# GpSimd's order rebuilt around the gathers of a paged attention kernel, and its startup rearranged

### What does this kernel compute?

```python
q = einsum('bsd,ed->bse', x, Wq)            # 32 sequences x 32 tokens, 32 query heads of 128
k, v = the same with Wk, Wv                 # 8 key/value heads
q, k = rope(rmsnorm(q, q_norm_w), pos), rope(rmsnorm(k, k_norm_w), pos)   # pos = cache length + token
kc = k_cache[block_table]                   # 16 pages of 32 cached rows for each sequence
vc = v_cache[block_table]
scores = where(valid, q @ concat([kc, k]).T * SCALE, -1e30)
x = x + softmax(scores) @ concat([vc, v]) @ Wo.T
x = x + x @ W.T + 2.0 * lora(x, top-2 gates of 8 experts)
```

### Which lines change?

GpSimd's list in a step becomes: gather row 3, rotate block 0, one copy of all 16 index columns once the four gathers of the step have landed, gather row 0, rotate block 1, gather row 1, rotate block 2, gather row 2, table of the step after. (A block is one of the three projections of a step: keys with values, and two of queries.) Before, the copy was split in two and blocks 0 and 1 were both rotated ahead of row 0's gather. Spreading the new values into v_own moves from GpSimd (product with a row mask) to the scalar engine (four copies of 32 rows into a zeroed tile); the mean of squares moves from GpSimd to the vector engine. In the last pair of a step TensorE takes the first part of the output projection ahead of the next scores. At the start, the angles of all 8 tiles are formed at once (before: tile 0 first, the other 7 behind the third key transpose), cos comes from the same reduced angle as sin, and the first weights are split into high and low parts by halves.

```diff
 TensorE
-            proj(0, 0, (0, KC), 0)
-            proj(0, 1, (0, KC), 0)
+            for half in halves:
+                proj(0, 0, half, 0)
             turn_keys(0, 0)
+            for half in halves:
+                proj(0, 1, half, 0)
+            turn_k(0, 2)
             turn_keys(0, 1)
             turn_q(0, 0)
-            proj(0, 2, (0, KC), 0)
-            turn_k(0)
+            proj(0, 2, halves[0], 0, True)
+            score(0, 0)
+            proj(0, 2, halves[1], 0)
             turn_keys(0, 2)
-            score(0, 0)
...
+                    if p == PAIRS - 1:
+                        project_out(i, 0, (0, REP // 2), g * HALVES + WO_FIRST + 2)
                     if p + 2 < PAIRS:
                         score(i, p + 2)
...
-                    if p == PAIRS - 1:
-                        project_out(i, 0, (0, REP // 2), g * HALVES + WO_FIRST + 2)
                     weigh(i, p)
 ScalarE
+            def keep_v(i):
+                act.wait_ge(sm["raw_ready"], i * NBLK + 1)
+                act.wait_ge(sm["pv_done"], CREDIT + i * PAIRS)
+                act.nop(nofuse=True)
+                for b in range(ROWS):
+                    rows = slice(b * SEQ, (b + 1) * SEQ)
+                    kept = nc.scalar.activation(v_own[rows, b, :], v_next[rows, :], ACT.Copy)
+                kept.then_inc(sm["v_own_ready"], 1)
...
+                    if not last and p == PAIRS - 1:
+                        keep_v(i + 1)
 VectorE
+            def mean_square(i, k):
+                n = GK if k == 0 else REP
+                dve.wait_ge(sm["sq_ready"], i * NBLK + k + 1)
+                V.tensor_scalar(meansq[:, k, 0:n], sumsq[:, k, 0:n], 1.0 / D, EPS, ALU.mult, ALU.add
+                                ).then_inc(sm["ms_ready"], 1)
...
-            angles(slice(0, 1), small)
+            ang, turns = (a[:, :].rearrange("p (t n) -> p t n", t=TILES) for a in (rope_u, raw))
...
-            angles(slice(1, TILES), scores)
...
                         if p in (1, 2, 4):
                             rotate(i + 1, p // 2)
+                        if p in (1, 3, 5):
+                            mean_square(i + 1, p // 2)
 GpSimd
-            def take_indices(t, b0, b1, nth):
+            def take_indices(t, nth):
                 pool.nop(nofuse=True)
-                G.tensor_copy(step_idx[:, b0 * LC:b1 * LC], row_base[:, bass.ds(t * (ROWS * LC) + b0 * LC, (b1 - b0) * LC)]
+                G.tensor_copy(step_idx[:, :], row_base[:, bass.ds(t * (ROWS * LC), ROWS * LC)]
                               ).then_inc(sm["step_idx_ready"], 1)
...
-            def make_rstd(i, k):
...
             def rotate_sum(i, k):
...
                 G.tensor_tensor(rope_u[:, 0:w], rope_u[:, 0:w], rope_v[:, 0:w], ALU.add).then_inc(sm["sum_ready"], 1)
+                pool.wait_ge(sm["ms_ready"], nth)
+                G.tensor_tensor(rstd[:, 0:n], meansq[:, k, 0:n], minus_half[:, 0:n], ALU.pow).then_inc(sm["pow_ready"], 1)
                 pool.wait_ge(sm["sum_ready"], nth)
...
             def body(g, t, final):
...
-                keep_v(i)
-                b = ROWS - 1
-                take_indices(t, b, b + 1, 2 * i + 2)
-                gather(b, 0, LC)
...
+                b = ROWS - 1
+                pool.wait_ge(sm["pv_done"], CREDIT + i * PAIRS)
+                pool.nop(nofuse=True)
+                gather(b, 0, LC)
+                if last:
+                    return
+                rotate_sum(i + 1, 0)
...
-                for k in range(2):
-                    make_rstd(i + 1, k)
-                    rotate_sum(i + 1, k)
-                for row in range(ROWS - 1):
+                for row in range(ROWS):
                     pool.wait_ge(kv_in[row], (i + 1) * 16 * LC)
-                take_indices(tn, 0, ROWS - 1, 2 * i + 3)
+                take_indices(tn, i + 2)
                 next_values(0)
-                make_rstd(i + 1, 2)
+                rotate_sum(i + 1, 1)
+                next_values(1)
                 rotate_sum(i + 1, 2)
+                next_values(2)
                 if not (final and fixed and t == TILES - 2):
                     make_table(i + 2, (t + 2) % TILES if fixed else t + 2)
-                next_values(1)
-                next_values(2)
```

More of the change, by code:

```diff
@@ L90, in program @@
         sumsq = sb("sumsq", [P, NBLK, REP])
-        meansq = sb("meansq", [P, REP])
+        meansq = sb("meansq", [P, NBLK, REP])
         rstd = sb("rstd", [P, REP])
@@ L121, in program @@
         minus_half = sb("minus_half", [P, REP])
+        half_pi = sb("half_pi", [P, 1])
         row_i = sb("row_i", [BATCH, 1], I32)
@@ L128, in program @@
         step_idx = sb("step_idx", [P, ROWS * LC], I32)
-        row_mask = sb("row_mask", [P, ROWS])
         expert = sb("expert", [P, E_])
@@ L137, in program @@
         MISC = pb("MISC", [P, 512])
-        names = ("pos_in consts_in bt_in row_ready ident_ready iota_ready setup trig const_ready idx_ready scratch_free "
+        names = ("pos_in row_in consts_in lang_in bt_in ident_ready iota_ready setup trig const_ready idx_ready v_zero "
                  "stage0_in stage1_in w1_in w_hi_ready w_lo_ready xT_in x_hi_ready x_ready y_init y_in y_added y_stored "
@@ L231, in program @@
         w1_stage = soft[:, 0:KC * 512].rearrange("p (c n) -> p c n", c=KC)
-        small = soft[:, KC * 512:KC * 512 + 2 * (D // 2)].rearrange("p (a n) -> p a n", a=2)
         pages_i = v_own.bitcast(I32)[:, 0:2, :].rearrange("p b n -> p (b n)")
@@ L240, in next_tile, with table_parts @@
             return (g + 1, 0) if isinstance(t, int) and t == TILES - 1 else (g, t + 1)
+        def table_parts(t):
+            c, s = ((a[:, t, :] if isinstance(t, int) else a[:, bass.ds(t, 1), :].rearrange("p a n -> p (a n)"))
+                    for a in (cos, sin))
+            for z in range(2):
+                for f in range(2):
+                    cols = slice(f * 64, (f + 1) * 64)
+                    other = slice((1 - f) * 64, (2 - f) * 64)
+                    yield table[:, 2 * z, cols], c, norm_w[:, z, cols]
+                    yield table[:, 2 * z + 1, cols], s, norm_w[:, z, other]
         block = ctx.enter_context(nc.Block())
@@ L294, in _ @@
             sp.dma_start(w1_stage, wqkv[1, :, :].rearrange("p (c n) -> p c n", c=KC)).then_inc(sm["w1_in"], 16)
-            sp.wait_ge(sm["w_lo_ready"], 2)
-            load_half(0, 4)
-            load_half(0, 5)
             sp.wait_ge(sm["mask_made"], 1)
             sp.dma_start(mask_dram[:, :], y_tile.bitcast(BF16)[0:BATCH, 0:KEYS]).then_inc(sm["mask_stored"], 16)
+            for half in range(2):
+                sp.wait_ge(sm["w_lo_ready"], half + 1)
+                load_half(0, 4 + half)
             sp.wait_ge(sm["mask_stored"], 16)
@@ L309, in _ @@
             sp.wait_ge(sm["y_init"], 16)
-            sp.wait_ge(sm["trig"], 4 + ROWS)
+            sp.wait_ge(sm["trig"], 2 + ROWS)
             def body(g, t, final):
@@ L374, in _, with proj @@
             xs = lambda c: (x_hi[:, c, :], x_lo[:, c, :])
-            def proj(i, k, part, wcount):
+            def proj(i, k, part, wcount, new_keys_first=False):
                 first, n = part
@@ L381, in proj @@
                         pe.wait_ge(sm["x_ready"], i + 1)
+                    if k == NBLK - 1 and new_keys_first:
+                        pe.wait_ge(sm["kT_new_ready"], i + 1)
                     pe.wait_ge(sm["raw_ready"], i * NBLK + k)
@@ L398, in turn_keys, with turn_k @@
                 tr.then_inc(sm["kT_done"], 1)
-            def turn_k(i):
+            def turn_k(i, blocks):
                 pe.wait_ge(sm["rot_ready"], i * NBLK + 1)
-                pe.wait_ge(sm["raw_ready"], i * NBLK + NBLK)
+                pe.wait_ge(sm["raw_ready"], i * NBLK + blocks)
                 for h in range(GK):
@@ L465, in _ @@
             pe.wait_ge(sm["ident_ready"], 2)
-            proj(0, 0, (0, KC), 0)
-            proj(0, 1, (0, KC), 0)
+            halves = ((0, KC // 2), (KC // 2, KC // 2))
+            for half in halves:
+                proj(0, 0, half, 0)
             turn_keys(0, 0)
+            for half in halves:
+                proj(0, 1, half, 0)
+            turn_k(0, 2)
             turn_keys(0, 1)
             turn_q(0, 0)
-            proj(0, 2, (0, KC), 0)
-            turn_k(0)
+            proj(0, 2, halves[0], 0, True)
+            score(0, 0)
+            proj(0, 2, halves[1], 0)
             turn_keys(0, 2)
-            score(0, 0)
             turn_q(0, 1)
@@ L503, in body @@
                     if not last and p == 5:
-                        turn_k(i + 1)
+                        turn_k(i + 1, NBLK)
                     if not last and p == 6:
                         turn_q(i + 1, 1)
-                    if p == PAIRS - 1:
-                        project_out(i, 0, (0, REP // 2), g * HALVES + WO_FIRST + 2)
                     weigh(i, p)
@@ L581, in _, with sines @@
             act.dma_start(freq[:, :], inv_freq.to_broadcast([P, D // 2])).then_inc(sm["pos_in"], 16)
```

(179 more changed lines are left out.)

### What did one profiled run look like?

How to read it: one execution, slowest core, us unless ns; L and a number is a source line. 1 busy time by engine, 2 the same in 40 slices (tenths; PEclk the granted TensorE clock), 3 DMA queues, 4 the chain that set the end, 5 groups by cost and what they waited for, 6 DMA issues and landing times. The chain is left out here.

```text
span 1679.5 us, 29186 instructions
## 1 busy us (share of the span) xinstructions
PE 1383.3 (82%) x8896; PEld 1255.8 (75%) x8896; DVE 998.1 (59%) x2478; ACT 769.5 (46%) x1965; POOL 983.9 (59%) x1264
## 2 busy tenths in 40 slices
PE   3678888897878898887887888898787888888899
PEld 2577778786768787776777777787677887777887
DVE  5755656565565665556655555566666565555664
ACT  3444454444454444445444454444445444445541
POOL 5556666656665556666646666556666555665610
PEclk8799999998899999889998999999989998889999
DMA  5453343345343434435335343333535343433431
GB/s 188 146 156 121 96 129 101 107 126 163 115 148 108 130 107 132 125 91 157 125 115 170 96 125 100 107 115 126 172 116 156 105 118 120 125 96 124 120 103 51
DMA packets 73244, 207.04 MB, mean 123 GB/s; under 512 B 12177, under 2 KB 12465, under 8 KB 73009
## 3 DMA queue, kind: packets, MB, share of 16 engines
q0 software_dynamic: 40960, 134.25, 26.6%
q1 hardware_dynamic: 31392, 69.53, 13.1%
q10 hardware_dynamic: 816, 2.29, 0.4%
HBM read 195.77 MB, written 12.36 MB: 124 GB/s over the span
## 5 line engine op out<-in xcount | busy, mean ns | idle before, releaser
L1062 POOL DMA_INDIRECT kv_rows<-in_kv,step_idx x512 | 510.4, 997 | 188.6 <-issue 132.7
L815 DVE CUSTOM_DVE_ANT_0 soft<-SX,mask 128x544 f32<-128x544 f32 x256 | 185.0, 723 | 342.9 <-PE SX L181 342.4
L397 PE MATMUL KT<-ident,kv_rows 128*128 128x128 f32 x1024 | 177.7, 302 | 241.6 <-DMA kv_rows<-in_kv,step_idx 234.8
L397 PEld LDWEIGHTS KT<-ident,kv_rows 128*128 128x128 f32 x1024 | 128.8, 153 | 259.1 <-issue 236.2
L637 ACT ACTIVATE soft<-soft,min_all 128x544 f32<-128x544 f32 x256 | 191.9, 749 | 260.2 <-DVE min_all L815 257.3
L633 ACT ACTIVATE pT<-PT 128x640 f32<-128x640 f32 x256 | 178.8, 698 | 279.5 <-PE PT L438 279.4
L449 PEld LDWEIGHTS O<-pT,kv_rows 128*128 128x128 f32 x2048 | 283.4, 206 | 17.1 <-ACT pT L633 3.0
L449 PE MATMUL O<-pT,kv_rows 128*128 128x128 f32 x2048 | 290.2, 288 | 1.4 <-ACT pT L633 1.4
L181 PE MATMUL SX<-kT,qT_hi 128*128 128x288 f32 (+1 forms) x1024 | 255.2, 341 | 14.4 <-DVE qT_lo L861 11.7
L615 ACT ACTIVATE kT<-KT 128x512 fp32r<-128x512 f32 x256 | 151.3, 591 | 230.7 <-PE KT L397 230.7
L181 PEld LDWEIGHTS SX<-kT,qT_hi 128*128 128x128 f32 x1024 | 185.3, 219 | 18.7 <-DVE qT_lo L861 13.1
(11 more groups left out here) (207 smaller groups left out, 2604.4 us busy)
## 6 DMA issues: line engine op xcount, KB each, us to landing
mask<-mask_rows SPq DMA_DIRECT2D x64, 272.0 KB, 3.3
stage<-in_wqkv SPq DMA_DIRECT2D x22, 512.0 KB, 5.2
x_raw<-in_xT SPq DMA_DIRECT2D x32, 256.0 KB, 3.9
kv_rows<-in_kv,step_idx POOLq DMA_INDIRECT x512, 3.7
stage<-in_wo SPq DMA_DIRECT2D x16, 512.0 KB, 3.8
y_tile<-y_running SPq DMA_DIRECT2D x32, 256.0 KB, 3.3
y_running<-y_tile SPq DMA_DIRECT2D x31, 256.0 KB, 4.1
out<-kv_rows SPq DMA_DIRECT2D x8, 256.0 KB, 2.0
```

The costliest lines, as they stand in the source:

```text
L397: tr = nc.tensor.transpose(KT[:, c * P:(c + 1) * P], kv_rows[:, b, c, h * D:(h + 1) * D], ident[:, :])
L815: V.tensor_tensor_reduce(scores[:, p % 2, :], SX[:, SX_AT:SX_AT + KEYS], mask[:, b, :], 1.0, BIG, ALU.add, ALU.min, min_all[:, p:p + 1]).t ...
L1062: G.indirect_dma_start(kv_rows[:, b, c, :], None, kv[:, :], bass.IndirectOffsetOnAxis(ap=step_idx[:, b * LC + c:b * LC + c + 1], axis=0)). ...
```

### How fast was the old version?

| | before |
|---|---|
| time, median of 3 runs | 1675.08 us (1672.77 to 1676.43) |
| the profiled execution's own time / its span | 1681.27 us / 1679.5 us |
| PE busy | 1383.3 us (82%) |
| DVE busy | 998.1 us (59%) |
| POOL (GpSimd) busy | 983.9 us (59%) |
| ACT busy | 769.5 us (46%) |
| mean granted TensorE clock | 0.920 |

### What was predicted before the run?

TensorE was taken to set the pace of 32 steps, its largest wait being for gathers. From 1675, less 362 (235 stalls + 127 slow clock), plus 78, less 14, gives 1377; predicted 1385 us, 8 times in 10 between 1325 and 1460.

### Faster or slower?

New time over old: 0.8866, so faster.

| | before | after |
|---|---|---|
| time, median | 1673.92 us (1668.34 to 1676.43, 4 runs) | 1483.9 us (1480.49 to 1485.6, 4 runs) |
| span of the profiled execution | 1679.5 us | 1481.0 us |
| mean granted TensorE clock | 0.920 | 0.965 |

The ratio is 0.8866 (95% interval 0.8838 to 0.8895): the kernel became 11.3% faster. The forecast was 1385 us, between 1325 and 1460, so it had the direction and overstated the gain.

What follows compares the result with a forecast made beforehand.

Steps and rivals of the forecast that it cites:

- both gather stalls of a step: TensorE's waits before the key transposes, 62 stalls, 234.8 us: come from GpSimd's order, not its load, and both should go.
- row 0's gather is issued about 2 us after k_rot: GpSimd's list: k_rot ends at 818.6, issue estimated from 820.6 instead of 828.2, landing near 828, before the wait at 831.1.
- I take 2.5 us a step, 78 us: Cost coming back each step: second q_rot behind row 1's gather, low clock after part of that wait, denser vector and scalar work.
- 127 us of slow clock behind the gather stalls: TensorE's lower granted clock after each stall, 2.4 and 1.7 us in the step read, over 31 steps; counted as saved.
- the second query transpose behind row 1's gather: Second q_rot expected near 837.5, where an unstalled TensorE would turn it near 835.5; part of the wait followed by low clock.
- a gain of 14 us: At the start: the 11.2 us wait behind the late angles goes, and smaller things with it.

### Why the gain came, and why it was smaller than forecast

**The main cause.** The kernel became faster because the gathers are issued earlier in GpSimd's list. With only the order changed in the kernel before, the time went from 1671.4 to 1456.0 us and TensorE's wait for gathers from 234.8 to 0.9 us; the whole change measures 1483.9 us with 8.7 us of that wait. All other parts together cost 22 to 28 us (by the ratios and by the medians). With them but without the new order the kernel took 1917.1 us; a loop of waits between the gathers and the moved mean of squares is part of that time.

**What held.** The prediction said that both gather stalls of a step come from the order and not from GpSimd's load, and that they go. They went (62 stalls to 3). It estimated that row 0's gather is issued about 2 us after k_rot; the trace after has 1.05 us.

**The step that failed: "I take 2.5 us a step, 78 us" for what comes back.** This term was to cover new waits and the slow clock behind them. The waits for the low half of q, for the first q_rot and for the low half of the attention output come to 48.7 + 32.7 + 19.8 = 101 us, of which 6 us lie in the start: 95 us, 3.1 us a step, in waits alone. The clock came on top. The prediction counted 127 us of slow clock behind the gather stalls and took all of it as saved; TensorE's busy time, for the same 8896 matmuls, fell by 54.5 us only. In a usual step a wait of 2.08 us is again followed by 3.74 us at a granted clock of 0.55. That leaves 72 us, so what came back or was never saved is 95 + 72 = 167 us in place of 78.

**Part of that 72 us was never there.** The 127 us came from one step, taken for all. An estimate over the steps, adding up TensorE's busy time in each 2 us window times the missing share of the granted clock in it, gives about 102 us before, 38 us after, and 7 us in the kernel with the order alone and half of one row's gather left out, whose busy time is 1298.8 us, 84.5 us below before. So of the 72 us some 25 were never there and some 38 stayed; 9 us aren't accounted for.

**Which waits were missed.** The prediction named one new wait, the second query transpose behind row 1's gather. It is real: with the order alone it is 55.1 us, and it falls to 1.3 us when two of the four gathers ahead of it are left out. In the changed kernel it is 2.6 us, because another wait stands in front of it. The prediction did not look at the first query transpose, which by the same rule queues behind row 0's gather: 32.7 us. And it gave the mean of squares on the vector engine no price of its own, only a share in the 2.5 us. That instruction takes 0.16 us alone, but in most steps it meets a gather and a sum on GpSimd and takes 1.59 us, just ahead of the low half of q. Moved on the vector engine's list behind the last copy that the next scores need, with nothing else changed, it took the kernel to 1466.3 us.

**Waits in a row.** With the mean moved, the 48.7 us wait behind it went, and the output projection's wait fell from 19.8 to 3.8 us; but the second query transpose then waited 48.2 us, where it had waited 2.6, and the scores another 24.2 us, where it had been 3.8. TensorE's idle time stayed at 152 to 153 us, and the gain of 14 to 18 us is in its busy time, at a higher clock. The sum of a view of waits is not the sum of gains.

**The start.** The forecast was a gain of 14 us. The first transposes of probabilities start at 52.35 us in place of 59.48, a gain of 7.1 us. The 11.2 us wait behind the late angles shrank to 1.4 us, but the first key transposes now wait 4.4 us for their gather and those of the third pair 3.3 us.

**Open.** Of the 22 to 28 us that the other parts cost, the place of one mean accounts for 14 to 18. The rest, with the 7 us gained at the start to be added, wasn't taken apart: new values on the scalar engine, the output projection ahead of the scores, and the second mean, held 1.7 us, weren't run alone.

### What carries over to other kernels?

Where a serial engine issues the transfers that another engine waits for, put each issue directly behind what frees its buffer, and then look at everything that this pushes back by the length of the issue: here 5 us of gathers moved in front of each query rotation. Price a new wait with the slow clock behind it, from several steps and not from one, and expect that the wait behind it takes over a good part when it goes. When small work is moved to another engine, look where it lands on that engine's list and what it meets there: one mean cost 14 to 18 us by its place on the vector engine's list, and with GpSimd's old order the same mean closed a loop of waits.

### What did the runs show of the hardware?

A vector instruction on four numbers in each partition took 1.39 to 1.71 us in place of 0.16 where it arrived in the tail of an indirect gather that a GpSimd sum followed (0.58 to 0.90 us after the gather's start); it ended within 0.1 us of that sum. In one step where no sum followed the gather it took 0.30 us and ended with the gather. Where it arrived 0.27 us after the start of a gather it still took 0.16 us. Written with two tensor inputs it was held just as long where the sum followed (84.2 against 83.8 us for 96 of them), but took 0.15 us in the step without the sum. A neighbour with an input in PSUM was never lengthened, and one with two SBUF inputs (rope_u from raw and table) kept its 0.69 us in all 59 cases where it began during a gather. The Trainium skill, page "SBUF — State Buffer", section "Who interferes with whom", says that the vector engine and GpSimd share one pair of SBUF ports as an exclusive lock for a whole instruction, that an operation with two SBUF inputs takes it against GpSimd reads too, and that one with at most one SBUF input outside the two-port modes does not. The traces agree for the neighbour with a PSUM input, and for the two-input form, which was held through GpSimd's sum, an instruction that reads SBUF. The form with one input was held too; by that rule it ran in a two-port mode, which no run shows. Why the two-input form, begun 0.26 us before the gather's end, did not finish ahead of the sum stays open.

The slow clock was not behind every wait: 3.74 us at 0.55, close to the lower of the two levels (0.50), followed a wait of 2.08 us, while after a wait of 1.48 us, with the mean moved, the clock stayed at 1.00, the upper level. That run's gain is this: TensorE's busy time fell by 18.4 us while the waits changed places.
